# Keys' multiplication by their inverse scales, on GpSimd instead of VectorE

### What does this kernel compute?

```python
def _fq_sym(x, axis):
    s = jnp.max(jnp.abs(x), axis=axis, keepdims=True) / 127.0
    s = jnp.maximum(s, 1e-08)
    q = jnp.clip(jnp.round(x / s), -127.0, 127.0) * s
    return x + jax.lax.stop_gradient(q - x)
...
kv = (cond @ Wkv + bkv).reshape(1, -1, 2, H, hd)
k, v = (kv[:, :, 0], kv[:, :, 1])
...
k = _fq_sym(k, axis=-1)
v = _fq_sym(v, axis=2)
```

### Which lines change?

The multiplication of a key block by its inverse scales goes from VectorE's list to GpSimd's, where it stands after the split of the later context tile and ahead of the wait for the rounded block. GpSimd waits for both transposes through a new semaphore, and the semaphore that tells that the block is multiplied, for which ScalarE's rounding, VectorE's next transpose and its maxima of the values wait, is now raised by GpSimd.

```diff
@@ def gpsimd(self, pool, j)
         for i, g, b in self.blocks_at(j - 1):
             w = self.span(g)
+            pool.wait_ge(self.scales_made, 2 * (i + 1))
+            nc.gpsimd.tensor_tensor(self.kb[i % self.KB][:, 0:w], self.kb[i % self.KB][:, 0:w], self.over_inv[:, 0:w], ALU.mult).then_inc(self.kn_ready, 1)
             pool.wait_ge(self.k_rounded, 2 * (i + 1))
             nc.gpsimd.tensor_tensor(self.kb[i % self.KB][:, 0:w], self.kb[i % self.KB][:, 0:w], self.over_scale[i % 2][:, 0:w], ALU.mult).then_inc(self.kd_ready, 1)
@@ def vector_keys(self, dve, i, g)
         st(nc.vector.reciprocal(inv, scale))
         if i >= 1:
             dve.wait_ge(self.kn_ready, i)
-        nc.vector.transpose(over_inv, repeat(inv.rearrange("p (n a) -> p n a", a=1), 2, HD)).then_inc(self.step, 1)
-        st.n += 1
+        nc.vector.transpose(over_inv, repeat(inv.rearrange("p (n a) -> p n a", a=1), 2, HD)).then_inc(self.scales_made, 1)
         if i >= 2:
             dve.wait_ge(self.kd_ready, i - 1)
-        st(nc.vector.transpose(over_scale, repeat(scale.rearrange("p (n a) -> p n a", a=1), 2, HD)))
-        nc.vector.tensor_tensor(kb, kb, over_inv, ALU.mult).then_inc(self.kn_ready, 1)
+        nc.vector.transpose(over_scale, repeat(scale.rearrange("p (n a) -> p n a", a=1), 2, HD)).then_inc(self.scales_made, 1)
```

More of the change, by code:

```diff
@@ L285, in __init__ @@
         self.k_bias_loaded = sem("k_bias_loaded")
-        self.own_loaded = sem("own_loaded")
+        self.own_loaded, self.scales_made = sem("own_loaded"), sem("scales_made")
         self.k_stored = [env.nc.alloc_semaphore(f"kv_k_stored{i}") for i in range(self.KB)]
```

### Where does the old version spend its time?

The page is one execution under the profiler, slowest core; times in us unless marked ns, Lnnn a source line. Parts: engine busy times, 40 slices in busy tenths (PEclk is TensorE's granted clock), DMA queues, the critical chain, the costliest instruction groups (busy, mean ns, idle before and its releaser), DMA issues. The chain is left out here.

```text
span 1286.5 us, 17944 instructions; the slowest of 8 cores (1252.4 to 1286.5 us)
## 1 busy us (share of the span) xinstructions
PE 1186.9 (92%) x6483; PEld 768.6 (60%) x6483; DVE 988.3 (77%) x1853; ACT 527.4 (41%) x832; POOL 416.6 (32%) x356
## 2 busy tenths in 40 slices
PE   7899999998999998999699999979999988877788
PEld 5486576575576776656475656644555564356652
DVE  4488479589689999957989758988999983767841
ACT  3252243243243343424243233327999992631011
POOL 3132233233233332313233233214666651141200
PEclk9788888999999999999799999979999998998989
DMA  9886695996665545522389982738889869976000
GB/s 268 253 253 187 190 270 144 275 283 209 191 199 177 168 123 166 162 74 91 98 260 319 303 273 63 236 103 308 280 282 295 276 209 324 323 235 211 1 1 4
DMA packets 154374, 260.00 MB, mean 202 GB/s; under 512 B 17640, under 2 KB 78184, under 8 KB 154160
## 3 DMA queue, kind: packets, MB, share of 16 engines
q1 hardware_dynamic: 133840, 207.04, 52.2%
q10 hardware_dynamic: 20448, 51.83, 12.9%
HBM read 206.24 MB, written 52.59 MB: 201 GB/s over the span
## 5 line engine op out<-in xcount | busy, mean ns | idle before, releaser
L482 POOL TENSOR_TENSOR kv_ctxT_lo<-kv_ctxT,kv_ctxT_hi 128x512 fp32r<-128x512 f32 (+1 forms) x101 | 129.7, 1285 | 447.8 <-ACT kv_ctxT_hi L444 447.7
L465 ACT ACTIVATE kv_keys<-banks,kv_k_bias 128x512 f32<-128x512 f32 (+1 forms) x104 | 69.5, 671 | 347.2 <-PE banks L422 338.0
L411 PE MATMUL banks<-kv_w_hi,kv_ctxT_hi 128*128 128x512 f32 x404 | 172.7, 428 | 9.4 <-DVE kv_values L546 7.8
L496 POOL TENSOR_TENSOR kv_keys<-kv_keys,kv_over_scale 128x512 f32<-128x512 f32 (+1 forms) x101 | 129.8, 1286 | 147.9 <-ACT kv_keys L474 147.9
L422 PE MATMUL banks<-kv_ctxT_hi,kv_w_hi 128*128 128x512 f32 (+1 forms) x416 | 164.8, 396 | 0.0
L422 PE MATMUL banks<-kv_ctxT_hi,kv_w_lo 128*128 128x512 f32 (+1 forms) x416 | 164.6, 396 | 0.0
L422 PE MATMUL banks<-kv_ctxT_lo,kv_w_hi 128*128 128x512 f32 (+1 forms) x416 | 164.5, 395 | 0.0
L411 PE MATMUL banks<-kv_w_lo,kv_ctxT_hi 128*128 128x512 f32 x404 | 162.9, 403 | 0.0
L411 PE MATMUL banks<-kv_w_hi,kv_ctxT_lo 128*128 128x512 f32 x404 | 162.2, 401 | 0.0
L1621 PE MATMUL banks<-common 64*128 64x512 f32 (+1 forms) x416 | 119.1, 642 | 10.3 <-DVE common L1650 5.3
L411 PEld LDWEIGHTS banks<-kv_w_hi,kv_ctxT_hi 128*128 128x128 f32 x404 | 78.6, 195 | 63.3 <-issue 46.1
(11 more groups left out here) (404 smaller groups left out, 2089.9 us busy)
## 6 DMA issues: line engine op xcount, KB each, us to landing
kv_ctxT<-ctxT SPq DMA_DIRECT2D x50, 512.0 KB, 8.6
v_d<-kv_values SPq DMA_DIRECT2D x25, 1024.0 KB, 6.2
k_d<-kv_keys SPq DMA_DIRECT2D x200, 128.0 KB, 5.2
common<-ctxT SPq DMA_DIRECT2D x24, 1024.0 KB, 11.8
common<-ctx ACTq DMA_DIRECT2D x48, 512.0 KB
common<-k_d SPq DMA_DIRECT2D x44, 512.0 KB, 5.8
ca_values<-v_d ACTq DMA_DIRECT2D x24, 544.0 KB, 5.7
common<-L_ffn_Wg SPq DMA_DIRECT2D x8, 1024.0 KB, 9.5
```

Of the source, the lines that this page charges most:

```text
L411: last = self.env.nc.tensor.matmul(bank[0:self.rows(j), :], a[:, c, cols], b[:, c, D:2 * D], start=c == 0 and m == 0, stop=c == ND - 1 and ...
L465: last = nc.scalar.activation(self.kb[i % self.KB][:, cols], self.kbank[i % 2][:, cols], ACT.Identity, bias=self.bk[:, part:part + 1])
L482: self.env.nc.gpsimd.tensor_tensor(self.c_lo[g % 2][:, :, cols], self.raw[n % self.RAW][:, :, self.in_load(t)], self.c_hi[g % 2][:, :, col ...
L496: nc.gpsimd.tensor_tensor(self.kb[i % self.KB][:, 0:w], self.kb[i % self.KB][:, 0:w], self.over_scale[i % 2][:, 0:w], ALU.mult).then_inc(s ...
```

### How long did it take before?

| | before |
|---|---|
| time, median of 3 runs | 1330.22 us (1276.6 to 1366.28) |
| profiled execution, its own time | 1288.28 us |
| its span, slowest core | 1286.5 us |
| TensorE busy | 1186.9 us (92%) |
| VectorE busy | 988.3 us (77%) |
| ScalarE busy | 527.4 us (41%) |
| GpSimd busy | 416.6 us (32%) |
| spans of the 8 cores | 1252.4 to 1286.5 us |

### What happened to the run time?

The kernel now needs 2.7% more time.

The changed kernel takes 1332.58 us (median of 10 runs, 1314.16 to 1362.31), the kernel before 1295.0 us (median of 10 runs, 1276.6 to 1373.54). The ratio, taken over the runs in which neither die of the chip stood at a lower clock than the other, is 1.027, with a 95% interval of 1.017 to 1.037: the kernel is slower, by about 35 us (0.027 x 1295; the medians of all runs differ by 37.6 us). The interval rules out that nothing changed, but not that the loss is under 2%. The 1330.22 us ahead of the prediction were the median of the first 3 of those 10 runs of before. The clock that TensorE is granted differs between cores and runs of one kernel, so from here on cores of like clock are compared: core 5 of both profiled executions (1258.5 us at a mean clock of 0.972 before, 1298.2 us at 0.964 after).

What follows compares the result with a forecast made beforehand. The prediction took TensorE to bound the kernel while keys and values are projected. It summed -4 us of shrinking waits and +8 us of other stages' work coming later to about +4 us: 1334 us, range 1278 to 1372.

Steps and rivals of the forecast that it cites:

- +4 us: Whole kernel: -4 us of waits that shrink and +8 us of other stages' work coming later.
- Projection is bound by TensorE: Key and value projection: TensorE sets the pace, busy 192.5 of 200 us from 400 to 600 us, VectorE 172.8.
- 76 us off VectorE: Key blocks: VectorE saves 0.75 us in each of 101, off the path but for 7.8 us of TensorE's waits.
- GpSimd had the room: GpSimd per value tile: with one more pass of about 1.3 us it needs 3.9 of 8.3 us.
- The order: GpSimd's queue: multiplication behind the split, so the value maximum begins 3.9 us later and ScalarE's rounding 2.8 us later.
- the two buffers of values and keys hide most of the delay: Values and keys: their two buffers were to hide most of the delay from the later maximum and rounding.
- sum of +8 us: Other stages: ScalarE's and VectorE's work for them coming later was to cost +8 us.
- VectorE's new wait: Value maxima, per key block: VectorE trades its 0.7 us for a wait of at least 0.6 us.
- The way to slower that the prediction named: Projection: new wait exceeds the saving by 0.4 us in 101 blocks, VectorE sets the pace, 40 us more: 1370 us.

### Why was the prediction half right?

**The cause.** The changed kernel is slower, 1332.58 us against 1295.0 (medians of 10 runs; ratio 1.027, 1.017 to 1.037). The moved multiplication stands behind the split of a later context tile in GpSimd's list, and VectorE's value maxima, which reuse the tile of inverse scales, wait for it, 234.6 us in all on core 5. By that wait what stands behind the maxima in VectorE's list comes late, above all the reciprocal of the softmax sums of the first cross-attention. TensorE, which never waited for the scaled softmax before, waits 12.3 us for it. With the multiplication ahead of the split, and all passes on the same engines, TensorE did not wait for it, and the kernel took 1286.17 us, 0.994 of before (0.990 to 0.998). With a tile of their own for the maxima, so that only ScalarE still waited, the loss on cores of like clock fell from 44 to 10 us; with ScalarE's rounding put off as well, so that neither engine waited, nothing was left of it (-1.4 us). So neither the pass nor the place costs this time by itself: the kernel before lost 0.4% when only the signal took the way behind the split, and 0.8% when GpSimd made as long a pass that no other engine waited for. It takes both, the pass at that place, and why the loss is then more than the sum of the two is not shown. The scaling was done 2.2 us before the transposes needed it in the kernel before, and a short delay may have gone unseen in this slack.

**The time and the chances.** The forecast was 1334 us and no change as the likeliest case; slower by over 2% had a chance of 0.20. The time of 1332.58 us came close to the number only because the forecast started from 1330.22 us, a median of 3 runs that lay 35 us above the later median of 10. As a change, +4 us was forecast and about 35 us measured. That the time came out so near is luck.

**What was right.** Projection is bound by TensorE, and 76 us off VectorE win next to nothing: VectorE's busy time fell by 110 us on core 5 (988.6 to 878.3), and the kernel got slower; even with the multiplication first the gain was only 7 us on cores of like clock. GpSimd had the room. The order was read rightly too: the maximum was to come 3.9 us later and the rounding 2.8 us later, both behind the split; in an event of the changed kernel the split begins at 178.19 us, the multiplication behind it at 179.45, the rounding at 180.77 and the maximum at 180.87.

**The step that failed** is "the two buffers of values and keys hide most of the delay", with its sum of +8 us for ScalarE's and VectorE's work for the other stages coming later. It should have been some 45 us: that much less the kernel lost on cores of like clock when both waits were taken away (44.1 + 1.4). The buffers did hide it from the projection: TensorE's waits for the value copies on core 5 were 8.1 us before and 9.9 after. They don't stand between the projection and the other stages, which share VectorE's list. There the delay comes through in every softmax of the first cross-attention: the reciprocal of its sums stands behind the maximum, ScalarE's scaling waits for the reciprocal, and TensorE waited 12.3 us in four waits where before it waited none. Freed of only ScalarE's wait (the rounding one event later), the kernel still took 1.030 of before, beside 1.037 for the changed kernel on the same chip, and TensorE still waited 12.7 us there; freed of only VectorE's wait (a tile of their own for the maxima) it waited 3.9 to 8.3 us; of both, not at all on the core looked at.

**Two terms were too small or missing.** VectorE's new wait was put at 0.6 us or more per block; it was 2.4 us (234.6 us in 98 waits on core 5), as a block's scales are mostly ready before ScalarE has made what GpSimd's split waits for. And each of these waits of TensorE costs twice, for which the sum had no term. The windows view of core 5 of the changed kernel around one of the four:

```profile
176.00:182.00 6.00, 6.00 (x26) 4.51 (x24) 3.58 (x6) 3.32 (x6) 2.84 (x3) 1.00 1.01 337
182.00:184.00 2.00, 0.14 (x1) 0.00 (x0) 1.93 (x6) 1.00 (x2) 1.28 (x1) 1.00 0.17 62
184.00:186.00 2.00, 1.25 (x6) 1.25 (x7) 1.97 (x4) 1.77 (x3) 0.15 (x1) 0.57 0.56 131
186.00:188.00 2.00, 2.00 (x9) 1.71 (x8) 0.05 (x1) 0.00 (x0) 2.00 (x2) 0.58 0.00 0
188.00:190.00 2.00, 2.00 (x10) 1.66 (x9) 1.47 (x3) 1.27 (x2) 0.59 (x2) 1.00 0.82 217
```

The second number from the start of the columns is TensorE's busy time; the first number behind the five engines is the granted clock. After a gap of 2.6 us the clock is 0.57 and 0.58 (for the most part the 1.2 GHz level) while TensorE works again. In the changed kernel such a fall follows the wait at each of the four softmaxes, before at none; over 50 to 400 us idle time and lost clock make 26 us more than before (16.2 + 9.5). The Trainium skill, "TensorE: Matmul & The Clock Gate", Part 1, says that "the default state is throttled, and activity releases the throttle"; the trace agrees, with the gap at 182 us and the clock of 0.57 behind it.

**The way to slower that the prediction named** had the right cause, the wait at the maxima, and a wrong course: VectorE was to set the pace, for 40 us. VectorE never did; its busy share fell, from 86% of 400 to 600 us to 72% on core 1. The loss comes at single points where another stage needs it.

**What stays open.** After the first cross-attention core 5 loses another 10 to 15 us (the end of the first experts, L1311, moved from 766.4 to 804.3 us, the last softmax transposes by 24 us). The waits of TensorE there grow one by one (for the experts' results from 1.1 to 3.8 us, for the value copies from 1.0 to 8.3 us after 480 us, while before 480 us they fell from 7.0 to 1.6). That these come from the same wait is argued, as the whole loss goes when the multiplication stands first; it was not taken apart. The extra pass on GpSimd that no other engine waits for cost the kernel before 0.8%, and beside it VectorE's multiplication took 846 instead of 698 ns; whether that is all of it wasn't tried.

### What carries over to other kernels?

Before an operation is moved to an idle engine, write down what stands ahead of it in that engine's list and what that waits for: here a split that waits for ScalarE, which in its own list waits first for the next key block from TensorE. Then ask not only who waits for the moved operation, but what stands behind the waiter in its own list: buffers protect only the stage that they belong to. Where the receiving engine has room, put the moved operation first; here that turned 1.027 to 1.037 of before into 0.994. It has a price, to be looked for in what now stands behind it: TensorE's waits for the low halves that the split makes grew from 2.1 to 6.9 us (core 7).

### What did the hardware show that I had not expected?

VectorE's busy time fell by 110 us on core 5, although the multiplication that left it was only 71.9 us. The rest is more than covered by an operation that didn't move, the running maximum (L572, 128x128, two inputs in SBUF). It had a median of 942 ns before and 293 ns after, and a total of 75.2 us against 29.7. It is long when GpSimd works beside it. Of the 47 between 50 and 400 us on core 5 of the kernel before, 25 began while GpSimd was in one of its operations, and 23 of these took 0.99 to 1.22 us; the other 22 all took 0.29 us. With the multiplication first, one that began 0.21 us after GpSimd's split (168.61 and 168.40 us) took 1.24 us and ended with the split, within 0.2 us. In the changed kernel it begins while GpSimd waits for the rounding: all 44 in the same stretch took 0.29 us. The Trainium skill, "GPSIMD Engine Reference", section 1, names contention of GpSimd with VectorE's instructions that have two inputs in SBUF or run in a 2-port mode; the trace agrees, with 1.24 against 0.29 us for one shape. So a part of VectorE's busy time in a profile is waiting for GpSimd, and it shows in no wait view.

The same multiplication took a median of 693 ns on VectorE and 1285 ns on GpSimd, a factor of 1.85.

The granted clock was not only full or half. In the run with a tile of their own for the maxima core 7 stood at 0.81 from 100 to 200 us while TensorE was busy 99.76 of 100 us, and core 3 at 1.00 over the same time; core 1 of the kernel before stood at 0.81 from 50 to 200 us, and core 3 at 1.00. This is not the fall after a gap, as TensorE had hardly any. In the traces of this case every core with such stretches had a mean clock below 0.955 (core 1 of the kernel before 0.945 and 1286.5 us, core 3 0.977 and 1252.4 us), and they moved medians by as much as the variants did (both waits taken away: 1328.29 us as the median of the runs, with before beside it at 1293.11, but 1.4 us below before on cores of like clock). Comparing single cores at a like clock was the way around it. What sets them off is not shown.
